# Adding the two halves of a tile's messages on VectorE instead of in TensorE's sum of runs

**Profile.** One profiled execution on the slowest core, in us unless ns is written; L12 is line 12 of the kernel. 1 busy time (PEld: TensorE's weight loads), 2 busy tenths in 40 slices (PEclk: granted clock), 3 DMA queues, 4 the chain that ended last, 5 costly groups with the idle time before them and its releaser, 6 DMA issues. The chain is left out here.

```text
span 3297.0 us, 50134 instructions
## 1 busy us (share of the span) xinstructions
PE 2456.4 (75%) x13961; PEld 1822.9 (55%) x13961; DVE 2875.4 (87%) x8392; ACT 1934.8 (59%) x4969; POOL 2412.3 (73%) x2414
## 2 busy tenths in 40 slices
PE   6999999999998788888888888577777736663000
PEld 4555555555554566666666666477777735553000
DVE  4999999999998899999999999689888868786667
ACT  2776776776775788888888888445444411110000
POOL 5677777777775677777777777677777778888770
PEclk9999999999999899999999999899999968776555
DMA  8989889986221999999999999499999889999999
GB/s 294 391 286 308 253 265 271 260 258 187 87 82 48 325 285 286 286 281 286 283 284 286 283 285 271 148 315 338 339 327 335 289 306 417 418 417 416 415 414 370
DMA packets 647435, 963.86 MB, mean 292 GB/s; under 512 B 76093, under 2 KB 417728, under 8 KB 635514
## 3 DMA queue, kind: packets, MB, share of 16 engines
q1 hardware_dynamic: 540192, 718.33, 64.8%
q0 software_dynamic: 85216, 193.31, 17.8%
q10 hardware_dynamic: 21748, 49.02, 3.8%
HBM read 504.94 MB, written 463.41 MB: 294 GB/s over the span
## 5 line engine op out<-in xcount | busy, mean ns | idle before, releaser
L1105 PE MATMUL y_ps_rel<-w_basis,ht_rel 128*128 128x512 f32 x1568 | 740.3, 595 | 1.3 <-DVE two_rel L923 1.3
L792 POOL DMA_INDIRECT agg<-rows_rel,put_c x392 | 387.8, 989 | 162.0 <-issue 96.0
L1384 ACT ACTIVATE h_node<-base_node,shift_node,rstd_node 128x128 f32<-128x128 f32 x1176 | 500.4, 483 | 1.6 <-DVE shift_node L1464 1.6
L1244 POOL DMA_INDIRECT base_and_means<-rows_node,odd_c x392 | 388.0, 990 | 145.3 <-issue 118.1
L1235 POOL DMA_INDIRECT term_node<-agg,src_c x392 | 393.4, 1004 | 122.4 <-issue 122.4
L1900 POOL DMA_INDIRECT gat_l<-base_and_means,src_c x392 | 387.7, 989 | 123.5 <-issue 118.3
L400 POOL DMA_INDIRECT gat_rel<-in_x_dram,src_c x392 | 380.9, 972 | 120.5 <-issue 102.6
L923 DVE SCALAR_TENSOR_TENSOR two_rel<-y_ps_rel,coef,two_rel 128x128 f32<-128x128 f32 x1568 | 437.5, 341 | 0.0
L1105 PEld LDWEIGHTS y_ps_rel<-w_basis,ht_rel 128*128 128x128 f32 x1568 | 268.0, 191 | 192.2 <-issue 147.6
L1117 PEld LDWEIGHTS sum_ps_rel<-same_rel,two_rel 128*128 128x128 f32 x1568 | 236.5, 191 | 187.3 <-issue 173.6
L1042 ACT ACTIVATE part_rel<-y_ps_rel,coef 128x128 f32<-128x128 f32 x784 | 243.1, 362 | 144.0 <-PE y_ps_rel L1105 143.5
(11 more groups left out here) (226 smaller groups left out, 6294.9 us busy)
## 6 DMA issues: line engine op xcount, KB each, us to landing
pairs_l<-base_and_means SPq DMA_DIRECT2D x112, 512.0 KB, 5.9
base_and_means<-zero_row SPq DMA_DIRECT2D x49, 1024.0 KB
means<-zero_row SPq DMA_DIRECT2D x49, 1024.0 KB
first_node<-in_x_dram SPq DMA_DIRECT2D x196, 256.0 KB
term_node<-agg SPq DMA_DIRECT2D x196, 256.0 KB
x<-base_node SPq DMA_DIRECT2D x196, 256.0 KB, 4.7
base_and_means<-done_node SPq DMA_DIRECT2D x196, 256.0 KB
out_dram<-last_z_l SPq DMA_DIRECT2D x98, 512.0 KB, 10.0
```

The source lines that it names most:

```text
L792: nc.gpsimd.indirect_dma_start(agg, bass.IndirectOffsetOnAxis(ap=put_c[:, t:t + 1], axis=0), rows[:, m % KEPT, j, :], None).then_inc(s_sca ...
L1105: nc.tensor.matmul(y_ps[(q + j) % 2][:, c * 512:(c + 1) * 512], ht[:, q, j, :], w_basis[:, 4 * c:4 * c + 4, :], start=True, stop=True).the ...
L1244: nc.gpsimd.indirect_dma_start(pair.rearrange("n (k f) -> (n k) f", k=2), bass.IndirectOffsetOnAxis(ap=odd_c[:, t:t + 1], axis=0), rows[:, ...
L1384: last = nc.scalar.activation(h[:, n % 2, j * P:(j + 1) * P], base[:, n % SLOTS, j * P:(j + 1) * P], ACT.Relu, bias=shift[:, b % 2, c:c + ...
```

**Old kernel.**

| what | value |
|---|---|
| median of 3 runs | 3288.36 us (3288.1 to 3289.91) |
| profiled execution, its own time | 3298.76 us |
| its span | 3297.0 us |
| TensorE (PE) busy over the span | 2456.4 us, 75% |
| VectorE (DVE) busy over the span | 2875.4 us, 87% |
| ScalarE (ACT) busy over the span | 1934.8 us, 59% |
| GpSimd (POOL) busy over the span | 2412.3 us, 73% |

**Task.**

```python
def _L0_gnn_ref(x, weight, w_comp, h_bias, src, dst, etypes):
    W = jnp.einsum('rb,bio->rio', w_comp, weight)
    h = jnp.einsum('ni,rio->rno', x, W)
    msg = h[etypes, src]
    node_repr = jax.ops.segment_sum(msg, dst, num_segments=N_NODES)
    node_repr = node_repr + h_bias
    return node_repr
...
h = jnp.maximum(_layernorm(x, axis=-1), 0.0)
x = x + _L0_gnn_ref(h, L0_gnn_weight, L0_gnn_w_comp, L0_gnn_h_bias, src, dst, edge_type_16)
h = jnp.maximum(_layernorm(x, axis=-1), 0.0)
x = x + _L1_gnn_ref(h, L1_gnn_enc_w, L1_gnn_enc_b, L1_gnn_lin_l_w, L1_gnn_lin_l_b, L1_gnn_lin_r_w, edge_index)
```

**Change tried.** After its six message operations VectorE adds the second accumulator to the first, once that last operation is done. TensorE multiplies only the first half with `same`, with one matmul, and waits for the addition of that tile. The counts of `s_acc` go from 6 to 7 a tile; what `products` waits for stays the same operations.

```diff
                                 if n >= 2:
-                                    dve.wait_ge(s_acc, (m * HALF + j) * 6 + (n - 1))
+                                    dve.wait_ge(s_acc, (m * HALF + j) * 7 + (n - 1))
                                 nc.vector.scalar_tensor_tensor(acc[:, a, :], y[:, b * P:(b + 1) * P], c, prior,
                                                                ALU.mult, ALU.add).then_inc(s_acc, 1)
+                            dve.wait_ge(s_acc, (m * HALF + j) * 7 + 6)
+                            nc.vector.tensor_tensor(acc[:, 0, :], acc[:, 0, :], acc[:, 1, :], ALU.add).then_inc(s_acc, 1)
...
-                                    pe.wait_ge(s_acc, (m * HALF + j) * 6 - (10 if c else 6))
+                                    pe.wait_ge(s_acc, (m * HALF + j) * 7 - (12 if c else 8))
...
                         def sum_runs(m, q, j):
-                            if m == HALVES - 1 and j >= HALF - 2:
-                                pe.wait_ge(s_acc, (m * HALF + j) * 6 + 6)
+                            pe.wait_ge(s_acc, tile(m, j) * 7)
                             if j == 0:
                                 pe.wait_ge(s_same, m + 1)
                             if at_least(m, 1) or j >= 2:
                                 pe.wait_ge(s_carried, tile(m, j) - 2)
-                            s = (q + j) % 2
-                            for a in range(2):
-                                last = nc.tensor.matmul(sum_ps[s][:, 0:P], two[:, j, a, :], same[:, q, j, :],
-                                                        start=(a == 0), stop=(a == 1))
-                            last.then_inc(s_summed, 1)
+                            nc.tensor.matmul(sum_ps[(q + j) % 2][:, 0:P], two[:, j, 0, :], same[:, q, j, :],
+                                             start=True, stop=True).then_inc(s_summed, 1)
```

**Predicted.** VectorE alone was to set the relational stage's pace: 917 us of work plus 122 us of additions, with 10 to 20 us idle, about 1050 us. Some 60 us on top of 3288.4 us gave 3350 us, range 3326 to 3374 us.

**Outcome.** Change in run time: +1.8%.

The changed kernel takes 3351.25 us (median, 3345.07 to 3353.85), beside 3289.73 us for the kernel before in the same comparison. The ratio is 1.0182, 95% interval 1.0171 to 1.0193: 61.5 us slower. The profiled execution took 3354.36 us, its span is 3352.6 us.

What follows compares the result with a forecast made beforehand.

Steps and rivals of the forecast that it cites:

- the price is more than the slack: Relational stage, VectorE: the added addition costs 310 ns a tile, 122 us in all, against about 70 us idle.
- how the price is made up: VectorE's addition: about 275 ns for 128 columns, plus waiting for the operation ahead, less overlap with the next; 310 ns.
- The size of the wait: Ahead of VectorE's addition: a lost overlap of 60 ns and a gap of 34 ns a tile.
- what TensorE sheds: Sums of runs on TensorE: halving 1568 instructions removes about 119 us, so its busy time falls to about 825 us.
- what the saved matmul is worth: Relational stage: TensorE's saving is worth at most VectorE's present idle time, about 70 us.
- idle time left: VectorE in the relational stage: two buffers of products keep it fed, leaving 10 to 20 us idle.
- later stages: Program after the relational stage: claimed not to change.
- The way to no change: VectorE's addition costs under 180 ns a tile, hidden in idle time: about 3286 us; within 0.2% given chance 0.02.

**Why the prediction was right, and where its steps were off.**

**The cause.** The change was forecast at 3350 us and took 3351.25 us, against 3289.73 us before, because VectorE, which was 93% busy in the relational stage, got an addition that it could not take in its idle time. Over windows of 988 us before and 1047 us after, its busy time rose by 107.6 us and its idle time fell by 48.6 us (70.6 to 22.0). The last message operation of the stage came 57.0 us later. With the addition alone, written to a buffer that nothing reads and with both matmuls kept, the kernel took 3346.59 us, 55.7 us over its own kernel before: the addition explains the slowdown without the rest of the change.

**Right: the price is more than the slack.** The forecast put the addition at 310 ns a tile, 122 us in all, against 70 us of idle time. With a second such addition the kernel took 3474.41 us, 123 us more than with one, so 314 ns a tile where hardly any idle time is left (322 ns by the last message operations of the two profiles). From a kernel with one matmul, no addition and fewer scatters, in which VectorE was 99% busy, to the changed kernel the last message operation moved from 994.1 to 1115.5 us, 121 us or 310 ns a tile.

**Off in its parts: how the price is made up.** The forecast read four message operations in 1.12 us as 280 ns apart and put the overlap lost at the new wait at 60 ns. The span of four holds three distances and one whole duration, so they are (1.12 - 0.34) / 3 = 0.26 us apart, and the overlap is 80 ns. The addition lasts 291 ns, not 275, and the next operation starts 210 ns after the addition's start, so this overlap too is 80 ns and not 60. The two misses on the overlap cancel, one adding 20 ns and the other taking 20 off, which is luck; what is left is the duration, and the sum of 80 + 34 + 210 = 324 ns lies near 310. The size of the wait was also underrated: with the addition moved behind the carry, so that it waits for nothing that still runs, the kernel took 3298.51 us. That is 53 us less, where 37 were expected from 95 ns a tile. The corrected 80 + 34 = 114 ns would give 45 us; the addition itself is also 10 ns shorter there (282 instead of 292 ns), and the few us that remain are not explained. Thus 53 of the 61.5 us hang on the place of the addition, and what is left is a ratio of 1.0025.

**Off, without effect: what TensorE sheds.** The forecast took the sums of runs' busy time, 238.2 us, halved it and let TensorE fall from 942.57 to about 825 us. It stayed at 924.5 us. The busy times of TensorE's groups overlap one another (before, products and sums of runs have 740.3 and 238.2 us, together more than the engine's 942.57), so a group's busy time is not what leaves with half of its instructions: half as many sums show 144.1 us for 750 instructions, about 151 us for all 784, which is 88 us less and not 119, and the products in turn show 783.4 us instead of 740.3. The step did no harm because VectorE, with 1025 us, stayed above TensorE all the same.

**What such a wait costs.** The traces here show it for an operation that waits for its direct forerunner: without such a wait a message operation starts 80 ns before the forerunner's end, with it the addition starts 34 ns after, and one operation put between them brought the kernel 53 us. The Trainium skill's page "VectorE: DVE Perf Modes", section "The DRAIN you can't avoid", says that the next operation does not start until the pipeline is empty, but that one that is not held starts earlier; the message operations agree with the latter. The Trainium skill reports in the same section a series of copies in which a semaphore after each of them cost nothing extra. In this kernel the semaphore is signalled after every operation too, but waiting for it right behind its operation is not free. For this kernel the measurement decides.

**Right in the changed kernel, incomplete as a rule: what the saved matmul is worth.** The forecast said that TensorE's saving is worth at most VectorE's idle time. In the changed kernel it was worth nothing measurable: with one matmul and with two, VectorE did 1240 instructions between 400 and 700 us, since its own work already filled the stage. Alone, with no addition and so with the second accumulator left out of the sums, the halved matmul brought 17 us (3274.23 us), not the 50 that VectorE's idle time promises. What the forecast lacked is GpSimd: it issues a gather and a scatter in 2.56 us, back to back, and once the three half steps of row buffers were full of rows that waited for their scatters, at about 420 us, the tiles came at this pace. From 400 to 1000 us ScalarE waited 32.1 us for scatters to free them, and not at all in the kernel before. With four sevenths of the scatters the halved matmul brought 71 us (3220.93 us), 64 of them by the stage's last message operation (994.1 instead of 1058.5 us), so the bound of 70.6 us idle holds. The kernel before did not change by leaving those scatters out (3289.78 us), so there it was TensorE and not GpSimd that held VectorE back. In the changed kernel VectorE's pace, 2.66 us a tile, is slower than GpSimd's, and the omission did no harm.

**Nearly right: idle time left. Right: later stages.** The forecast left 10 to 20 us of idle time beside the price; 22 us remain, 13 of them the gaps ahead of the additions, which it had counted in their price, so 9 us answer to its 10 to 20. The rest of the program takes 2238.5 us before and 2237.1 us after.

**The way to no change did not come about.** An addition under 180 ns a tile would have hidden in the idle time. As placed, it costs 310 to 324 ns. Behind the carry its price is near that bound, and the kernel is within 0.3% of the one before: the last message operation comes at 1063.6 us, beside 994.1 us in the kernel with one matmul, no addition and fewer scatters, 69.5 us or 177 ns a tile. That is a little low, because the latter kernel still waited 5.7 us ahead of its message operations; with these it is 192 ns.

**What to carry to other kernels.**

Before work is moved from one nearly full engine to another, compare the price on the receiver with the receiver's idle time, and take the price from start to start, with what a wait for the operation just ahead costs. An operation that needs its direct forerunner's result is better placed behind an independent one: here that was worth 53 of 61.5 us. A third engine that runs end to end at nearly the same pace, while buffers take up what it falls behind, can cap what relief of the first can bring. Here GpSimd did so, though no wait for it in the profile before names it and its busy share from 400 to 700 us was only 76%. And the busy time of a group of TensorE's instructions is not what leaving out half of them frees.

**What the runs showed of the hardware.**

A VectorE addition of 128x128 float32 that waits for its direct forerunner starts 34 ns after the forerunner's end, where message operations that don't wait for theirs start 80 ns before it. With an independent operation in between, no gap shows ahead of the addition; in either place the next operation starts about 210 ns after the addition's start. Most of GpSimd's gathers and scatters of 128 rows take 0.97 to 0.99 us each, with 0.30 us between them, so a gather and a scatter come to 2.56 us. When scatters held TensorE up for 3.44 us, after a stretch at full clock, its granted clock from 488 to 492 us was 0.50 (1.2 GHz), and four instructions of 512 columns took 3.62 us instead of 1.88 us; over 400 to 700 us the granted clock was 0.95. So the halt cost more than the wait itself.
